# Decoder layer on one core: the first norm's high and low fp16 parts made before the transposition, which two DMA transposes a batch then do

**Profiler page.** One profiled execution on the slowest core, in us unless ns is written; L12 is line 12 of the kernel. 1 busy time (PEld: TensorE's weight loads), 2 busy tenths in 40 slices (PEclk: granted clock), 3 DMA queues, 4 the chain that ended last, 5 costly groups with the idle time before them and its releaser, 6 DMA issues. The chain is left out here.

```text
span 2396.2 us, 63089 instructions
## 1 busy us (share of the span) xinstructions
PE 2327.8 (97%) x21818; PEld 1492.4 (62%) x21818; DVE 2032.3 (85%) x3663; ACT 1291.9 (54%) x2063; POOL 805.9 (34%) x1339
## 2 busy tenths in 40 slices
PE   7999999999999999999998799999999899989999
PEld 5677777777777777777775344444444344458888
DVE  7888888888888888888888788889999999986665
ACT  4555555555555555555554477768888544433332
POOL 4444444444444444444444122224555300000000
PEclk9999999999999999999999799999999999999999
DMA  3111111111111111111110377767889899899996
GB/s 104 44 42 42 42 42 42 42 40 40 42 42 42 42 42 42 42 42 42 39 42 28 115 262 271 266 251 242 287 289 288 275 325 304 302 333 339 335 334 244
DMA packets 165053, 361.50 MB, mean 151 GB/s; under 512 B 17419, under 2 KB 57931, under 8 KB 165016
## 3 DMA queue, kind: packets, MB, share of 16 engines
q1 hardware_dynamic: 141128, 293.11, 37.0%
q10 hardware_dynamic: 23888, 67.91, 7.1%
HBM read 184.79 MB, written 176.16 MB: 151 GB/s over the span
## 5 line engine op out<-in xcount | busy, mean ns | idle before, releaser
L1801 PE MATMUL ps<-R,wh 128*128 (+1 forms) x2304 | 697.5, 381 | 8.7 <-DVE R L1494 4.2
L1801 PE MATMUL ps<-R,wl 128*128 (+1 forms) x1152 | 438.3, 380 | 0.0
L1801 PEld LDWEIGHTS ps<-R,wh 128*128 128x128 f16 x2304 | 226.0, 98 | 302.0 <-issue 21.9
L1876 PE MATMUL ps<-wh,R 128*128 128x256 f16 x1536 | 253.2, 274 | 3.7 <-DVE R L1656 3.7
L1876 PE MATMUL ps<-wl,R 128*128 128x256 f16 x768 | 210.1, 274 | 0.0
L597 DVE TENSOR_REDUCE mtile<-ps 128x16 bf16<-128x1280 f32 x128 | 191.0, 1492 | 11.5 <-PE ps L939 11.4
L1801 PEld LDWEIGHTS ps<-R,wl 128*128 128x128 f16 x1152 | 113.1, 98 | 129.5 <-issue 1.6
L358 POOL TENSOR_TENSOR ve<-mv,epst 128x2 f32<-128x2 f32 x192 | 38.3, 199 | 434.1 <-DVE mv L501 434.1
L1748 ACT ACTIVATE uq<-ps,sc 128x1024 int16<-128x1024 f32 x96 | 106.9, 1114 | 141.5 <-PE ps L1801 132.8
L1763 ACT ACTIVATE R<-R 128x1024 f16<-128x1024 int16 x96 | 94.4, 1046 | 154.8 <-PE ps L1876 145.3
L805 ACT ACTIVATE expT<-ps 128x512 f32<-128x512 f32 x320 | 163.6, 604 | 2.1 <-PE ps L963 1.4
(11 more groups left out here) (238 smaller groups left out, 5418.5 us busy)
## 6 DMA issues: line engine op xcount, KB each, us to landing
gate_scratch<-gs ACTq DMA_DIRECT2D x96, 512.0 KB, 3.0
product_scratch<-gs SPq DMA_DIRECT2D x96, 512.0 KB, 4.2
R<-product_scratch SPq DMA_DIRECT2D x96, 512.0 KB, 6.4
gf<-gate_scratch SPq DMA_DIRECT2D x48, 512.0 KB, 4.8
gs<-gate_scratch SPq DMA_DIRECT2D x48, 512.0 KB, 4.7
level_scratch<-gz SPq DMA_DIRECT2D x96, 256.0 KB, 3.2
xf<-level_scratch SPq DMA_DIRECT2D x96, 256.0 KB, 3.5
xin<-in_x SPq DMA_DIRECT2D x64, 256.0 KB, 2.6
```

The costliest lines, as they stand in the source:

```text
L1801: last = te.matmul(o, lhs[:, w, col:col + P], tokens(n, k, part), start=(k == 0 and q == 0), stop=(k == KC - 1 and q == 2))
L1876: last = te.matmul(o, lhs[par][:, c0:c0 + P], rhs[:, 2, w0:w0 + D], start=(k == 0 and q == 0), stop=(k == FT - 1 and q == 2))
```

**Timings so far.**

| what | value |
|---|---|
| time, median of 3 runs | 2399.22 us (2398.33 to 2399.6) |
| the profiled execution | time 2397.92 us, span 2396.2 us |
| TensorE (PE) busy in the span | 2327.8 us, 97% |
| VectorE (DVE) busy | 2032.3 us, 85% |
| ScalarE (ACT) busy | 1291.9 us, 54% |
| GpSimd (POOL) busy | 805.9 us, 34% |
| DMA, mean over the span | 151 GB/s |

**Reference program.**

```python
def _layernorm(x, axis=-1, eps=1e-05):
    m = jnp.mean(x, axis=axis, keepdims=True)
    v = jnp.var(x, axis=axis, keepdims=True)
    return (x - m) / jnp.sqrt(v + eps)

x = x + _L0_attn_ref(_layernorm(x, axis=-1), L0_attn_Wqkv, L0_attn_Wout, L0_attn_bout)
x = x + _L0_xattn_ref(_layernorm(x, axis=-1), ctx_768, mask_BxS2_bf1, L0_xattn_Wq, L0_xattn_Wk, L0_xattn_Wv, L0_xattn_Wo)
x = x + _L0_ffn_ref(_layernorm(x, axis=-1), L0_ffn_w_gate, L0_ffn_w_up, L0_ffn_w_down)

# inside the first of them
qkv = x @ Wqkv
q, k, v = jnp.split(qkv, 3, axis=-1)
...
q, k = jax.nn.relu(q), jax.nn.relu(k)
kv = jnp.einsum('bhnd,bhnc->bhdc', k, v)
out = jnp.einsum('bhnd,bhdc->bhnc', q, kv) * z[..., None]
```

**Change tried.** For every batch but the first, ScalarE and VectorE write the high and the low part from the untransposed tile `xn1` in SBUF into two fp16 tiles `xn1h` (128 x 512 each). SyncE waits for both, and for the queries of the batch before, and then issues two `dma_start_transpose`, SBUF to SBUF, 128 KB each, into `xn1T`, whose layout changes so that four blocks of 128x128 lie one after the other. TensorE's four transposes of `xn1` go, and it waits for both transfers ahead of `keys_and_values(1)`. ScalarE writes its part after `qT`, VectorE its part ahead of the low part of `oT`. The load of x for batch b+3 is issued behind the wait for both parts. Batch 0 is transposed by TensorE as before.

```diff
@@ -156,7 +156,8 @@
         xn1 = sb("xn1", [P, NT, D], F32)
         xn2 = sb("xn2", [P, NT, D], F32)
         xn3 = sb("xn3", [P, NT, D], F32)
-        xn1T = [sb(f"xn1T{i}", [P, KC, N], F16) for i in range(2)]
+        xn1T = [sb(f"xn1T{i}", [P, NT, KC, P], F16) for i in range(2)]
+        xn1h = [sb(f"xn1h{i}", [P, NT * D], F16) for i in range(2)]
         xn2T = [sb(f"xn2T{i}", [P, KC, N], F16) for i in range(2)]
         xn3T = sb("xn3T", [P, KC, N], F32)
         qT = sb("qT", [P, KC, N], F32)
@@ -229,6 +230,7 @@
         p_q2, a_q2, v_q2l = sem("p_q2"), sem("a_q2"), sem("v_q2l")
         a_wa, v_wa = sem("a_wa"), sem("v_wa")
         v_xl = [sem(f"v_xl{i}") for i in range(2)]
+        d_x1h, d_x1l = sem("d_x1h"), sem("d_x1l")
         v_oTl, v_o2Tl = sem("v_oTl"), sem("v_o2Tl")
         g_k, g_ks = sem("g_k"), sem("g_ks")
         p_s, v_max = sem("p_s"), sem("v_max")
@@ -319,6 +321,17 @@
                 sp.dma_start(W3[:, n, :].rearrange("p (m i) -> p m i", m=tiles), w.rearrange("(m p) i -> p m i", p=P)).then_inc(ld_w3[n], 16)
             load_ctx(1, 1)
 
+            def first_norm_ready(b):
+
+                sp.wait_ge(p_q, b)
+                sp.wait_ge(a_xn[0], b + 1)
+                sp.wait_ge(v_xl[0], b + 1)
+
+            def transpose_first_norm():
+
+                for half, s in enumerate((d_x1h, d_x1l)):
+                    sp.dma_start_transpose(xn1T[half][:].rearrange("p t k c -> p (t k) c"), xn1h[half][:]).then_inc(s, 16)
+
             def store_xn(b, par):
 
                 sp.wait_ge(a_xn[2], b + 1)
@@ -331,7 +344,12 @@
                     sp.dma_start(x2_d[b - 1], x2[1 - par][:].rearrange("p t d -> p (t d)")).then_inc(st_x2[1 - par], 16)
                 if there(b + 3) and not only(b, -2):
                     load_ctx(b + 3, 1 - par)
+                    first_norm_ready(b + 2)
                     load_x(b + 3, 1 - par)
+                elif there(b + 2) and not only(b, -2):
+                    first_norm_ready(b + 2)
+                if there(b + 2) and not only(b, -2):
+                    transpose_first_norm()
                 if there(b - 1):
                     store_xn(b - 1, 1 - par)
 
@@ -503,7 +521,7 @@
 
             def normalise(i, b, src, dst):
                 dve.wait_ge(g_rs[i], b + 1)
-                ge(dve, p_xn[i], b)
+                ge(dve, p_xn[i] if i else a_xn[i], b)
                 for t in range(NT):
                     last = vec.tensor_scalar(dst[:, t, :], src[:, t, :], mv[i][:, t, 0:1], rstd[i][:, t:t + 1],
                                              ALU.subtract, ALU.mult)
@@ -584,9 +602,16 @@
 
             def low(bank, parts, scale, s):
 
-                vec.scalar_tensor_tensor(out=parts[1][:].rearrange("p k n -> p (k n)"), in0=ps[:, bank, :], scalar=scale,
-                                         in1=parts[0][:].rearrange("p k n -> p (k n)"), op0=ALU.mult,
+                hi, lo = (t[:].rearrange("p k n -> p (k n)" if len(t.shape) == 3 else "p t k c -> p (t k c)") for t in parts)
+                vec.scalar_tensor_tensor(out=lo, in0=ps[:, bank, :], scalar=scale, in1=hi, op0=ALU.mult,
                                          op1=ALU.subtract).then_inc(s, 1)
+
+            def low_first_norm(b):
+
+                dve.wait_ge(a_xn[0], b + 1)
+                ge(dve, d_x1l, 16 * (b - 1))
+                vec.scalar_tensor_tensor(out=xn1h[1][:], in0=xn1[:].rearrange("p t d -> p (t d)"), scalar=NUP, in1=xn1h[0][:],
+                                         op0=ALU.mult, op1=ALU.subtract).then_inc(v_xl[0], 1)
 
             def at_batch(ap, b):
                 return ap[:, b:b + 1] if isinstance(b, int) else ap[:, bass.ds(b, 1)]
@@ -703,6 +728,8 @@
                     aggregate(2, b - 1)
                 if only(b, NB):
                     low_weights(1)
+                if there(b + 2) and not only(b, -2):
+                    low_first_norm(b + 2)
                 if s:
                     dve.wait_ge(a_oT, b + 2)
                     low(0, oT, VUP, v_oTl)
@@ -722,9 +749,6 @@
                     first_residual(b + 1, 1 - par)
                     small_values(b + 1, 1 - par)
                     aggregate(1, b + 1)
-                if there(b + 2) and not only(b, -2):
-                    dve.wait_ge(a_xn[0], b + 3)
-                    low(3, xn1T, NUP, v_xl[0])
                 if s:
                     normalise(1, b + 1, x1[1 - par], xn2)
                 if only(b, -1):
@@ -797,7 +821,14 @@
 
             def copy_xn(i, b, bank, dst, scale):
                 act.wait_ge(p_xn[i], b + 1)
-                sc.activation(dst[:].rearrange("p k n -> p (k n)"), ps[:, bank, :], ACT.Copy, scale=scale).then_inc(a_xn[i], 1)
+                sc.activation(dst[:].rearrange("p k n -> p (k n)" if i else "p t k c -> p (t k c)"), ps[:, bank, :], ACT.Copy,
+                              scale=scale).then_inc(a_xn[i], 1)
+
+            def high_first_norm(b):
+
+                act.wait_ge(v_xn[0], b + 1)
+                ge(act, d_x1h, 16 * (b - 1))
+                sc.activation(xn1h[0][:], xn1[:].rearrange("p t d -> p (t d)"), ACT.Copy, scale=NUP).then_inc(a_xn[0], 1)
 
             def exponentials(b, c):
 
@@ -850,6 +881,8 @@
                     act.wait_ge(p_q, b + 2)
                     ge(act, p_num, b + 1)
                     sc.activation(qT[:].rearrange("p k n -> p (k n)"), ps[:, 2, :], ACT.Relu, scale=1.0 / (WUP * NUP)).then_inc(a_q, 1)
+                if there(b + 2) and not only(b, -2):
+                    high_first_norm(b + 2)
                 if only(b, -1):
                     hide(2, NB // 2)
                 if t_:
@@ -865,8 +898,6 @@
                 if t_:
                     for c in CHUNKS:
                         exponentials(b, c)
-                if there(b + 2) and not only(b, -2):
-                    copy_xn(0, b + 2, 3, xn1T[0], NUP)
                 if only(b, NB):
                     high_weights(1)
                 if there(b - 1):
@@ -1015,7 +1046,7 @@
 
                 for i, j in PASSES:
                     for k in range(KC):
-                        last = te.matmul(ps[:, t, :], xn1T[i][:, k, t * P:(t + 1) * P],
+                        last = te.matmul(ps[:, t, :], xn1T[i][:, t, k, :],
                                          (wah, wal)[j][:, k * 3 * D + D:(k + 1) * 3 * D],
                                          start=(i == 0 and j == 0 and k == 0), stop=(i == 1 and k == KC - 1))
                 last.then_inc(p_kv, 1)
@@ -1066,7 +1097,7 @@
                     te.transpose(ps[0:3, 2, 0:P], sm[:], ident[:]).then_inc(p_smx, 1)
                 if s:
                     pe.wait_ge(v_bd, b + 2)
-                    queries(2, 0, xn1T, v_xl[0], b + 2, p_q)
+                    queries(2, 0, [half[:].rearrange("p t k c -> p k t c") for half in xn1T], v_xl[0], b + 2, p_q)
                     if only(b, -1):
                         pe.wait_ge(v_wa, 2)
                     pe.wait_ge(a_cT, b + 2)
@@ -1110,13 +1141,6 @@
                 if s:
                     pe.wait_ge(a_oT, b + 2)
                     project(1, oT, 3, v_oTl, b + 2, p_att)
-                if there(b + 2) and not only(b, -2):
-                    pe.wait_ge(v_xn[0], b + 3)
-                    if t_:
-                        pe.wait_ge(a_e, exps_until(b, 0))
-                    elif s:
-                        pe.wait_ge(v_kT, b + 2)
-                    transpose_tiles(3, xn1, p_xn[0])
                 if there(b - 1):
                     pe.wait_ge(v_xn[2], b)
                     pe.wait_ge(v_oTl, upto(b + 2))
@@ -1127,7 +1151,11 @@
                     denominators(b, par)
                     weighted_values(b, par)
                 if there(b + 2):
-                    pe.wait_ge(v_xl[0], b + 3)
+                    if only(b, -2):
+                        pe.wait_ge(v_xl[0], 1)
+                    else:
+                        pe.wait_ge(d_x1h, 16 * (b + 2))
+                        pe.wait_ge(d_x1l, 16 * (b + 2))
                     ge(pe, v_x1, b + 2)
                     keys_and_values(1)
                 if s:
@@ -1166,7 +1194,10 @@
 
             pe.wait_ge(g_c, 3)
             pe.wait_ge(v_xn[0], 1)
-            transpose_tiles(3, xn1, p_xn[0])
+            for t in range(NT):
+                for k in range(KC):
+                    last = te.transpose(ps[:, 3, t * D + k * P:t * D + (k + 1) * P], xn1[:, t, k * P:(k + 1) * P], ident[:])
+            last.then_inc(p_xn[0], 1)
             pe.wait_ge(v_c, 8)
             for n, src in enumerate((first[:], valid[:], some[:, 0:1].broadcast_to([NB, P]), validx[:, 0], validx[:, 1])):
                 last = te.matmul(ps[:, 7, n * NB:(n + 1) * NB], src, ident[0:NB, 0:NB], start=True, stop=True)
```

**Predicted.** The prediction took TensorE to bound the attention phase: 2399 us less 28 us for the removed transposes, with moved work and hidden transfers adding nothing, sums to 2371 us. The stated forecast was 2372 us, range 2364 to 2500 us.

**After the run.** The edit hardly moved the run time (+0.38%).

The changed kernel takes 2408.76 us (median; 2408.33 to 2412.22), beside 2399.6 us for the kernel before in the same comparison: ratio 1.0038, 95% interval 1.0027 to 1.0049. The first norm's transposes are gone from TensorE, and the kernel is 9 us slower.

A forecast was written before the change was run, and what follows sets the result against it.

The forecast's parts named there:

- first step: Attention phase: TensorE bounds it, so four transposes less in each of 63 turns save 0.44 us a turn, 28 us.
- second step: Attention loop: ScalarE's and VectorE's work on the two parts stays as long; oT's low part slips 0.2 us into slack.
- third step: Ahead of TensorE's keys and values: the pair of transposing transfers takes 3 to 5 us, hidden within some 5.4 us.
- strongest other way: Transfers ahead of keys and values are slower: 7 us for the pair gives 2472 us; nearly as likely as the gain.
- each us beyond 5.4: Time the transfer pair has before TensorE's keys and values: some 5.4 us; any excess is paid 63 times.

**Why the prediction was wrong.**

The forecast was 2372 us, faster by 27 us; the changed kernel took 2408.76 us, slower by 9 us. A turn here is one pass of the attention loop, 20.17 us before and 20.31 us after. Places in a turn are counted from VectorE's first maximum in it.

**Its first step: TensorE bounds the attention phase, so 0.44 us less work a turn gives 63 x 0.44 = 28 us. This is the step that failed.** TensorE was busy all 960 us of the stretch looked at, but a second chain ended in the same moment. With the four transposes left out of the kernel before and nothing else moved, the time was 2399.75 us beside 2399.22 us, and the turn stayed at 20.17 us: the saved time turned up as a wait of TensorE's cross-attention queries for VectorE's low fp16 part of `xn2T`, the second norm's transposed tile. The matmuls that need it started 0.66 us behind the ones ahead of them, in the kernel before 0.23 us. So the transposes had been priced rightly at 0.44 us, and it was the limit that was wrong.

The second chain runs from TensorE's projection of the self-attention over VectorE's residual and small values, ScalarE's pair values, logarithm and exponential, to VectorE's quotient (at 12.69 us of the turn), and from there without a gap of VectorE to the low part. The removed transposes stood in TensorE's list behind that projection, so nothing on this chain waited for them. The sign could be read in the trace before: VectorE's low part ended at 604.12 us and TensorE's next weight load, which needs it, began at 604.17. A busy share of 100% told that TensorE had work, not that nothing else was as long. The rows of matmuls overlap, so short waits do not show in it: with the transposes out and a shorter second chain TensorE was again busy for 960 of 960 us, though each turn held a delay of 0.11 us.

**Its second step: the work on the two parts only moves, which the sum prices at nothing. This failed too, and it is the main cause of the slowdown.** What the step said of VectorE held: its low part of the first norm took 0.66 us in both kernels, and the low part of `oT` behind it slipped by 0.02 us. What it left out is GpSimd. At its new place VectorE's low part reads two tiles in SBUF while GpSimd does the third norm's small addition, which takes 0.55 us in place of 0.20. The third norm is normalised 0.35 us later, GpSimd waits for that before its key products, the second norm's scale comes behind them, and the second norm is normalised 0.35 us later as well. 0.20 us of that was slack ahead of the quotient (second norm at 11.84, VectorE free 0.65 us later at 12.49, quotient at 12.69), and 0.15 us went into the turn: 20.17 to 20.31 us, 9 us over 63 turns. With that low part of the changed kernel reading PSUM, same length and same place, the addition took 0.19 us, the turn 20.17 us, and the kernel 2401.16 us. This fits what the Trainium skill says in "GPSIMD Engine Reference", section "1. Specifications": GpSimd's SBUF interfaces are shared with VectorE, and VectorE's instructions with two SBUF inputs contend for them. The pair of runs agrees: two SBUF inputs 0.55 us, one 0.19 us.

**Its third step: a pair of transposing transfers takes 3 to 5 us and is hidden.** This held. Each took 1.25 us of its queue and landed 2.5 us after issue, so that the pair, one behind the other, took some 3.8 us. In one turn of the changed kernel, the second was issued by about 601.8 us and landed near 604.3 us, and TensorE began to read at 605.43 us. With the transfers left out the changed kernel took 2411.06 us, no less than the 2408.76 us with them, so they cost nothing that can be seen. The Trainium skill, "VectorE: DVE Perf Modes", section "The three transpose paths", gives 1309 ns for one bf16 block of 128x128 by DMA. Four blocks in a row would be 5.2 us by that figure, an estimate. The 2.5 us to landing measured here for four fp16 blocks are half of it, so the measurement decides.

**The strongest other way was the wrong one.** The prediction saw the danger in slow transfers, which by its reckoning would have cost 1 us a turn for each us beyond 5.4. The kernel became slower with the transfers hidden, by a delay that the prediction did not price. The measured 2408.76 us lies inside its range of 2364 to 2500 us only because the range was opened for slow transfers; that is luck.

**Where the 28 us are.** With two changes of order that shorten the second chain (ScalarE's logarithm and exponential ahead of its pair values, GpSimd's key products not waiting for the third norm) the kernel before took 2396.62 us with the transposes and 2378.51 us without. So the transposes are worth 18.1 us once the chain lets TensorE go on, 0.29 us a turn. Without them the matmuls that need the low part of `xn2T` still started 0.11 us a turn late, which is 7 of the remaining 10 us, an estimate from the starts. That these would come with a still shorter chain is only argued: it was not tried. Nor was the changed kernel with these last two edits. Another order tried on it, with the second norm's scale ahead of GpSimd's last key product and the same change on ScalarE, took 2398.12 us: the loss was gone, but the moved key product stretched the second norm on VectorE from 0.74 to 1.02 us, and the gain did not come.

**What to carry to other kernels.**

Before work is taken off an engine that is always busy, look at each point where it takes something from another engine, and at how long that thing had been ready. An input that was ready only 0.05 us before its use was here the sign of a second chain as long, and the work removed elsewhere in the turn became a wait there. When an instruction moves on an engine that is not the bottleneck, check what the other engines do at the new time, above all small links of a chain; an addition of two elements a partition carried 9 us here. If the removal brings nothing, shorten the other chain first, and measure the removal again on top.

**What the runs showed of the hardware.**

- A GpSimd addition of 128x2 elements took 0.20 us alone and 0.55 us under a VectorE instruction of 0.66 us with both tensor inputs in SBUF; with one input of that instruction in PSUM it took 0.19 us.
- It goes the other way too. Two VectorE `tensor_scalar` of 128x256 float32 in SBUF took 0.74 us alone, 1.02 us beside one GpSimd product of 128x256 fp16, and 1.19 us beside several of GpSimd's key products, in the two runs with the shorter chain.
- Two DMA transposes SBUF to SBUF of 128x512 fp16, in one queue behind each other, cost 1.25 us of the issuing queue each and landed after 2.4 to 3.2 us, 2.5 us in the median. The plain store of 128 KB landed after 1.8 us beside them and after 1.7 us without them.
- TensorE's matmul rows overlap. A delay of 0.43 us a turn, by the starts of the matmuls, showed as 0.28 us of idle time, and one of 0.11 us as none.
